# State-space layers: the product of delta and the convolved input on GpSimd instead of VectorE

**Profile.** How to read it: one execution, slowest core, us unless ns; L and a number is a source line. 1 busy time by engine, 2 the same in 40 slices (tenths; PEclk the granted TensorE clock), 3 DMA queues, 4 the chain that set the end, 5 groups by cost and what they waited for, 6 DMA issues and landing times.

```text
span 1944.9 us, 23262 instructions
## 1 busy us (share of the span) xinstructions
PE 1321.2 (68%) x7288; PEld 577.9 (30%) x7288; DVE 1413.1 (73%) x1847; ACT 894.1 (46%) x900; POOL 837.9 (43%) x368
## 2 busy tenths in 40 slices
PE   5567999999999699999744372744727447274433
PEld 3233333333334467777210120201202012020101
DVE  6586777877761523233168989899899998989997
ACT  2204555555556222323446373563735637255342
POOL 5300000000000100000078787887878878788975
PEclk9798999999999789999776585866858567585756
DMA  5550110110000000000062512435133341323420
GB/s 174 118 84 19 32 26 9 29 32 1 1 1 1 24 11 22 16 20 10 25 235 100 205 68 107 151 111 194 68 128 147 116 173 68 140 116 120 167 76 11
DMA packets 56562, 153.47 MB, mean 79 GB/s; under 512 B 8806, under 2 KB 16535, under 8 KB 56199
## 3 DMA queue, kind: packets, MB, share of 16 engines
q1 hardware_dynamic: 56506, 152.80, 23.9%
HBM read 127.80 MB, written 24.77 MB: 78 GB/s over the span
## 4 chain that ended last, share of the span: by engine, by line
DVE 17%; PE 12%; ACT 9%; issue 9%; POOL 4%; DMA 1%; DVEq 0%; SPq 0%; ACTq 0%; POOLq 0%
DVE m_decay L1408 10%; PE m_aside L1079 6%; DVE early L1408 3%; DVE m_prod L1430 2%; ACT m_decay L1275 2%; POOL xn L1329 2%; PE m_aside L1106 1%; PE m_aside L1097 1%; PE m_aside L1114 1%; POOL early L1329 1%; ACT L1275 1%; PE m_y L1137 1%; PE m_y L1147 1%; POOL m_prod L1339 1%; PE m_aside L1087 1%
## 5 line engine op out<-in xcount | busy, mean ns | idle before, releaser
L1329 POOL TENSOR_TENSOR xn<-m_du_rep,m_b_rep 128x1024 f32<-128x1024 f32 x171 | 421.8, 2482 | 396.2 <-DMA m_du_rep<-du_scr 332.6
L1147 PE MATMUL m_y<-m_prod,m_ysel 128*32 128x512 f32 x1024 | 204.2, 940 | 388.2 <-DVE m_prod L1430 388.2
L1275 ACT ACTIVATE m_decay<-m_delta_rep,m_neg_a 128x1024 f32<-128x1024 f32 x256 | 284.9, 1116 | 367.9 <-DVE m_prod L1430 328.0
L521 ACT ACTIVATE c_probs<-c_pst 128x1024 f32<-128x1024 f32 x256 | 261.6, 1023 | 187.6 <-PE c_pst L443 187.5
L1408 DVE TENSOR_TENSOR_SCAN m_decay<-m_decay,xn 128x1024 f32<-128x1024 f32 x128 | 292.7, 2287 | 20.7 <-ACT m_decay L1275 18.5
L1430 DVE TENSOR_TENSOR m_prod<-m_decay,m_c_rep 128x1024 f32<-128x1024 f32 x192 | 234.6, 1222 | 29.0 <-PE m_y L1147 12.0
L539 DVE CUSTOM_DVE_ANT_0 c_junk<-c_pmax,c_window 128x512 bf16<-128x512 f32 x256 | 175.9, 691 | 104.7 <-PE c_pmax L416 97.1
L416 PE MATMUL c_pmax<-c_kpack,c_qpack 114*128 (+1 forms) x512 | 201.8, 400 | 54.3 <-DMA c_qpack<-c_neg_rows 18.1
L1329 POOL TENSOR_TENSOR early<-m_du_rep,m_b_rep 128x1024 f32<-128x1024 f32 x85 | 211.4, 2487 | 36.7 <-DVE m_decay L1408 28.8
L403 POOL COPY c_v_cur<-v_all 128x256 f32 x8 | 3.2, 400 | 480.7 <-PE c_po L463 480.7
L1147 PEld LDWEIGHTS m_y<-m_prod,m_ysel 128*32 128x32 f32 x1024 | 35.7, 147 | 549.7 <-DVE m_prod L1430 427.0
(11 more groups left out here) (164 smaller groups left out, 1617.1 us busy)
## 6 DMA issues: line engine op xcount, KB each, us to landing
m_delta_rep<-delta_scr SPq DMA_DIRECT2D x64, 512.0 KB, 7.3
m_du_rep<-du_scr SPq DMA_DIRECT2D x64, 512.0 KB, 7.9
m_b_rep<-bc_scr SPq DMA_DIRECT2D x32, 512.0 KB, 3.9
m_c_rep<-bc_scr SPq DMA_DIRECT2D x32, 512.0 KB, 4.8
delta_scr<-m_delta SPq DMA_DIRECT2D x16, 512.0 KB, 2.6
du_scr<-m_soft SPq DMA_DIRECT2D x16, 512.0 KB, 3.0
c_qpack<-parts_scr SPq DMA_DIRECT2D x72, 64.0 KB
c_kpack<-parts_scr SPq DMA_DIRECT2D x72, 64.0 KB
```

The lines of the kernel that those rows point to most:

```text
L521: act.activation(probs[:, j % 8, :], pst[:, j % 2, :], ACT.Exp).then_inc(s["exp_done"], 1)
L1147: mm = pe.matmul(y[D_PER * j:D_PER * (j + 1), cut(n)], ysel[:, :], prod[:, (QUADS * Q + j) % RING_P, cut(n)], start=False, stop=True, skip ...
L1275: act.activation(decay[:, U % 2, :], delta_rep[:, r, :], ACT.Exp, scale=neg_a[:, K // BATCH % 2, p:p + 1]).then_inc(s["exp_done"], 1)
L1329: pool.tensor_tensor(drive[U % 3], du_rep[:, r, :], b_rep[:, sg, :], ALU.mult).then_inc(s["drive_done"], 1)
```

**Timings so far.**

| | us |
|---|---|
| time, median of 3 runs | 1931.95 (1929.34 to 1944.32) |
| the profiled execution: its own time, its span | 1946.65, 1944.9 |
| TensorE busy | 1321.2 (68%) |
| VectorE busy | 1413.1 (73%) |
| ScalarE busy | 894.1 (46%) |
| GpSimd busy | 837.9 (43%) |

**Reference program.**

```python
# second block: DIM 128, DEPTH 4, D_STATE 16, D_CONV 4, D_INNER 256, batch 2, length 1024, f32
def _selective_scan(u, delta, A, Bm, Cm, D):
    def step(h, inp):
        u_t, d_t, b_t, c_t = inp
        dA = jnp.exp(d_t[:, :, None] * A)
        h = dA * h + (d_t * u_t)[:, :, None] * b_t[:, None, :]      # d_t * u_t: the product that moves
        y = jnp.einsum('bds,bs->bd', h, c_t)
        return (h, y)
    ...
def _mamba_layer(x, in_w, cw, cb, xp_w, dtw, dtb, A_log, D, ow):
    xi, z = jnp.split(jnp.einsum('bld,ed->ble', x, in_w), 2, axis=-1)
    xc = silu(causal depthwise conv of xi + cb)
    dt, Bm, Cm = jnp.split(jnp.einsum('bld,ed->ble', xc, xp_w), [8, 24], axis=-1)
    delta = jax.nn.softplus(jnp.einsum('blr,dr->bld', dt, dtw) + dtb)
    y = _selective_scan(xc, delta, -jnp.exp(A_log), Bm, Cm, D)
    return jnp.einsum('bld,od->blo', y * jax.nn.silu(z), ow)
```

**Change tried.** The product of delta and xc (`du_of`, two halves a pass) leaves VectorE for all passes but the first, and stands in GpSimd's program behind the drives of units 23 and 25. VectorE formed it behind the scans of units 21 and 22.

```diff
@@ GpSimd
+            def du_of(K, h):
+                pool.wait_ge(s["delta_done"], K * NH + h + 1)
+                pool.wait_ge(s["xc_done"], K + 1)
+                pool.tensor_tensor(soft[:, h, :], delta[:, h, :], xc[:, K % BATCH, h, :], ALU.mult).then_inc(s["du_done"], 1)
+
             for U in range(PASSES * UNITS):
                 drive_of(U)
+                if U // UNITS + 1 < PASSES and U % UNITS in (23, 25):
+                    du_of(U // UNITS + 1, U % UNITS // 2 - 11)
                 if U >= 2 and on_pool(U - 2):
                     weigh(U - 2)
@@ VectorE
                         if 19 <= p < 21:
                             delta_of(K + 1, p - 19)
-                        if 21 <= p < 23:
-                            du_of(K + 1, p - 21)
                         if p == 26 and K % BATCH == 0 and K + 2 < PASSES:
                             taps_of(K // BATCH + 1)
```

**Predicted.** VectorE was taken to set the pace of the state-space passes. Some 4 us saved in each of four passes without taps, 16 us, and zero in three with taps gave 1916 us, 8 in 10 between 1900 and 1936.

**Effect.** Faster: a run takes 0.5% less time than it did.

The changed kernel takes 1923.86 us (median of 22 runs, 1913.14 to 1929.8) against 1934.31 us for the kernel before (22 runs beside them, 1917.99 to 1944.32): ratio 0.995, 95% interval 0.9934 to 0.9967, so 10 us less. The changed kernel's time is the same in both comparisons; that of the kernel before is not, and the experiments bear on why.

What follows compares the result with a forecast made beforehand.

Steps and rivals of the forecast that it cites:

- VectorE sets the pace, and a product on GpSimd costs what a drive does: State-space passes: VectorE busy 110 of 119 us, GpSimd 93 to 101; two products added to GpSimd, 2.4 us each.
- GpSimd's 4.50 us of idle time take the products, but the drives come late: Before unit 26's drive: idle about covers 4.8 us added; drive only 0.7 us earlier, units 26 and 27 wait 1 us each.
- About 4 us net in each of the four passes without taps, 16 us: Units 21 to 26: VectorE gets back 3.5 to 6 us a pass, less new waiting; some 4 us net, 16 in all.
- The gain is given back by the taps, behind three drives, about 7 us: Three passes with taps: that product, 4.95 us before, will stand behind three drives, about 7 us, cancelling the gain.
- The load of du_rep for the next pass keeps its trigger, so the later store does not show: End of a pass: the load is still triggered by the last quad's products, so the later store should cost nothing.
- The rival, a slower kernel: Units 26 to 31 and taps wait for GpSimd, 2.5 us net loss in seven passes: 1950 us; chance of slower 0.12.
- the zero: The net gain counted for each of the three passes with taps: zero.

**Why the prediction came close, and which of its terms were of the wrong size.**

The main cause, outright: the change takes two VectorE products off each of seven passes, together with the time that the second one waited behind GpSimd's drives, 21 to 28 us in all. It gives back 14 to 21 us, because GpSimd's longer row of work makes another product that VectorE still forms beside running drives, that of the conv weights and their taps, take 8.0 us instead of 2.6 to 4.95 in three passes, and makes scans wait 1.2 us in each of the other four. What is left was 10 us in the first comparison (ratio 0.995), and nothing in a second (1.0015, 0.9997 to 1.0033), in which the kernel before ran at 1921 us instead of 1934 and the changed one at 1924 as in the first.

The sum, from three traces of each kernel, is read from the distances between VectorE's scans in the seven stretches from unit 20's scan to the next pass. Removed in a pass: 0.9 us for the first product (unit 21 to 22, 4.45 us before and 3.54 after), and 2.1 or 4.5 us for the second (unit 22 to 23, about 5.6 or 8.0 before and 3.53 after), so 3.0 us where its wait was short and 5.4 where it was long. Given back: in a pass without taps 1.2 us for late drives (with GpSimd's product cut to 32 columns these stretches took 39.5 us instead of 40.7); in a pass with taps 0.1 us for late drives and the growth of the taps, 3.0 or 5.4 us.

| trace of the kernel before | first | second | third |
|---|---|---|---|
| long second products, of seven | 3 | 0 | 3 |
| long taps, of three | 3 | 0 | 1 |
| removed, us | 28.2 | 21.0 | 28.2 |
| given back, us | 14.1 | 21.3 | 18.9 |
| gain by this sum, us | 14.1 | -0.3 | 9.3 |
| gain in the stretches (changed kernel: 304.7 to 304.8 us in its three traces) | 13.8 | -0.7 | 9.2 |

Point by point:

- **VectorE sets the pace, and a product on GpSimd costs what a drive does.** Borne out: VectorE is still busy 109 of the 119 us of a pass, and GpSimd takes 2.35 us for the product against 2.4 forecast.
- **GpSimd's 4.50 us of idle time take the products, but the drives come late.** Borne out in kind: the drive of unit 26 starts 13.9 us after unit 21's scan instead of 14.8 (forecast 0.7 us earlier, measured 0.9), and VectorE waits 1.04 us at unit 27 and 0.1 at unit 26, 1.2 in all, where about 1 us at each had been forecast.
- **About 4 us net in each of the four passes without taps, 16 us.** Mis-sized: 4.1, 4.2, 4.1 and 1.7 against the first trace of the kernel before, 14 us; 1.8 in each against the second, 7 us. VectorE was put at getting back 3.5 to 6 us, and from scan to scan it got 3.0 or 5.4; but the upper end of that range was used for all four passes, as if the 4.75 us that the second product took in one pass were the price. It is one of two lengths, and which one comes changes with the execution.
- **The gain is given back by the taps, behind three drives, about 7 us.** Borne out in mechanism: 6.8 us of waiting, 8.0 us with the work, and 0.1 us lost in each such pass against the first trace. With the taps moved to unit 30, where GpSimd has a gap, the product took 1.21 to 1.25 us and the kernel 1900 us against 1924 beside it. But the zero rested on 4.95 us for the taps of the kernel before; where the taps and the second product both had the short wait, as in the second trace, each such pass loses 2.5 us.
- **The load of du_rep for the next pass keeps its trigger, so the later store does not show.** Borne out in pass 1: the request that stands ahead of it in the queue leaves 0.13 us after the end of unit 27's state product, as before, though the store comes later, and the scan that opens pass 2 follows without idle time.
- **The rival, a slower kernel: GpSimd stays behind to the pass's end, 1950 us.** It did not come: after the 1.04 us at unit 27 no scan of pass 1 waits for a drive.

The step that failed is thus the size of the waits in the kernel before. They were read from one execution and taken for fixed; that one was the slowest of the three traced, 1946.65 us where the other two took 1921.9 and 1932.42, and about 8.7 us of its lag lie ahead of the state-space layers, the rest mostly in these waits. The forecast of 16 us less lies 6 us from the first comparison and 19 from the second. That it came close to the first is in part luck: the kernel before had its longer times there.

The wait of the taps behind three drives hardly depended on the product's size: 7.15 us for 256 columns, 7.97 for 1024. How the two engines can hold each other up at all is told by the Trainium skill, on the page "SBUF — State Buffer", section "Who interferes with whom": a VectorE instruction with two SBUF inputs contends with a GpSimd instruction that reads SBUF. The same page of the Trainium skill, section "Summary: rules for kernel authors", says that the second of the two to issue blocks fully until the first finishes. With a block of that kind the wait would not depend on the product's size, and in these two durations the trace agrees; but here the taps waited for three instructions and not for one, and the measurement decides.

Open is what decides whether a product gets in after the first drive or after the last. The starts do not tell it: in the kernel before the second product starts 6.65 us after unit 21's scan both where it took 4.75 us and where it took 2.4. Nor is it shown why the taps of the changed kernel came out long in all nine passes traced, nor that they do so in every execution. That the time of the kernel before differs between the two comparisons because of these waits is argued from its three traces, not shown run by run: the start of the state-space layers moves by some 8.7 us between executions of either kernel, and the two comparisons were separate series, so a difference between series that has nothing to do with the waits is not ruled out.

**What to carry to other kernels.**

Before work is moved from VectorE to GpSimd, list the VectorE instructions that will still read both operands from SBUF: a fuller GpSimd does not only take longer, it can make each of them wait for its whole row of ready work, even a small one (7.15 us for 256 columns). Put them where GpSimd has a gap: moving the taps by four units took the changed kernel from 1924 to 1900 us. Letting one operand come from PSUM may do as well; it was not tried. And where a duration is several times that of its like beside it, trace the kernel a second time before that duration goes into a sum.

**What the runs showed of the hardware that was not expected.**

- One and the same instruction at the same place took 2.4 or 4.75 us (the second product of delta and xc), or 2.55 or 4.95 us (the taps), in different executions and passes: it ended about 1.1 us after the first or after the second of two drives that followed each other without a gap.
- The same shows where nothing was changed: in the last pass a VectorE sum over 512 columns with both operands in SBUF took 4.04 to 4.07 us in five of the eleven traces and 1.68 to 1.74 in the other six; its like two units later, which began with no drive running, took 0.66.
- VectorE's scans and state products, which have one operand in PSUM, took 2.27 to 2.30 and 1.20 to 1.23 us in all traces, also beside running drives.
- The blocking also goes the other way: a drive that starts just behind a product already begun took 3.3 to 3.4 us instead of 2.35 to 2.4.
